# Absorbed query weights formed with the key weights stationary, rotary weights split earlier and kept in DRAM

## The diff under test

Four things are edited. `absorb` is split: `absorb_raw` multiplies with the key weights as the stationary side (two heads on the two column halves, 192 moving columns), ScalarE copies the result to SBUF (`mraw`), and `absorb` turns it with transposes into the layout used before. The rotary weights are loaded and split in batches 5 and 6 (numbered from 0; the last subtraction may run into 7), their halves saved to a scratch in DRAM and loaded back once the last projections are done. VectorE copies an attention output to its place (`o_out`) behind the maximum of the next group's scores, instead of at the end of the present group. The orders of the second attention change on three engines.

```diff
+            def rope_load(c):
+                sp.dma_start(rope_raw[c][:], A["wqr"][c]).then_inc(s_rope_raw[c], 16)
+            def rope_save(c):
+                sp.wait_ge(s_rope_low, c + 1)
+                sp.dma_start(rope_scratch[0, c], bits(rope_hi[c])).then_inc(s_rope_saved, 16)
+                sp.dma_start(rope_scratch[1, c], bits(rope_lo[c][:])).then_inc(s_rope_saved, 16)
             def follow(b, par):
+                if left(b) == 2:
+                    rope_load(0)
+                    rope_load(1)
+                if left(b) == 1:
+                    sp.wait_ge(s_rope_saved, 64)
+                    rope_load(2)
...
                 if left(b) == 2:
-                    for i in range(2):
-                        sp.dma_start(wrb[i][:], A["wqrb"][:, i * NH // 2:(i + 1) * NH // 2, :]).then_inc(s_wrb, 16)
+                    rope_save(0)
+                    rope_save(1)
...
                     sp.dma_start(wa01[:], A["waT"][:, 0:2, :]).then_inc(s_wa, 16)
+                    rope_save(2)
...
-            sp.dma_start(wra[:], A["wqra"]).then_inc(s_wra, 16)
             sp.wait_ge(s_attended, KV * (B - 1))
+            sp.wait_ge(s_rope_saved, 96)
+            first, second = slice(0, NH // 2), slice(NH // 2, NH)
+            for i, whole in enumerate((wrh, wrl)):
+                for c, r in enumerate((first, second)):
+                    sp.dma_start(bits(whole[:, r, :].rearrange("p h c -> p (h c)")), rope_scratch[i, c]
+                                 ).then_inc(s_wr, 16)
...
             sp.dma_start(wvn[:], A["wvn"]).then_inc(s_wvn, 16)
...
+            wox_low(0, 8)
+            rope_low(2)
+            half_low(0)
+            half_low(1)
             wox_low(8, 12)
...
-                    if not more and g == 2:
-                        rope_high(1)
+                    if left(b) == 2 and g in (1, 2):
+                        rope_high(g - 1)
+                    if left(b) == 1 and g == KV - 1:
+                        rope_high(2)
...
+            def absorb_out(m):
+                act.wait_ge(s_absorb_raw, m + 1)
+                bank = B_S if m % 2 == 0 else B_O
+                for i in range(2):
+                    act.copy(mraw[m][:, 2 * i:2 * i + 2, :],
+                             ps[:, bank + i, 0:2 * QL].rearrange("p (a q) -> p a q", a=2)).then_inc(s_absorb_out, 1)
...
+                    if g >= 2:
+                        o_out(b, g - 2)
+                    elif not first:
+                        o_out(b - 1, g + 2)
...
-                    if g > 0:
-                        o_out(b, g - 1)
-                    elif not first:
-                        o_out(b - 1, KV - 1)
...
-            for p in range(EARLY):
-                combined_low(p)
             rope(0)
...
+            for q in range(1, 5):
+                rope(q)
             mask(0)
             mask(1)
+            for p in range(EARLY):
+                combined_low(p)
...
+            def absorb_raw(m):
                 bank = B_S if m % 2 == 0 else B_O
-                if m >= 2:
+                if m == 0:
+                    pe.wait_ge(s_wqb, 32)
+                    pe.wait_ge(s_exps, KV * B)
+                elif m == 1:
+                    pe.wait_ge(s_placed, OPIECES * KV * B)
+                else:
                     pe.wait_ge(s_absorbed_low, 2 * (m - 1))
-                for i in range(first, last):
-                    h = 8 * m + i
-                    pe.matmul(ps[:, bank, KL * i:KL * i + KL], wqb[:, h, 0:P], wkn[:, h, :], start=True, stop=True)
-                    mm = pe.matmul(ps[0:QB, bank + 1, KL * i:KL * i + KL], wqb[:, h, P:QL], wkn[:, h, :],
-                                   start=True, stop=True)
+                for i in range(4):
+                    o = ps[:, bank + i // 2, QL * (i % 2):QL * (i % 2) + QL]
+                    for odd in range(2):
+                        h = 8 * m + 2 * i + odd
+                        mm = pe.matmul(o[KL * odd:KL * odd + KL], wkn[:, h, :], wqb[:, h, :], start=True, stop=True)
+                mm.then_inc(s_absorb_raw, 1)
+            def absorb(m):
+                bank = B_S if m % 2 == 0 else B_O
+                pe.wait_ge(s_absorb_out, 2 * m + 2)
+                for i in range(4):
+                    pe.transpose(ps[:, bank, P * i:P * i + P], mraw[m][:, i, 0:P], ident[:])
+                    tr = pe.transpose(ps[0:QB, bank + 1, P * i:P * i + P], mraw[m][:, i, P:QL], ident[:])
+                tr.then_inc(s_absorbed, 1)
...
             turn(1, B_PROJ, 0, 1)
-            pe.wait_ge(s_wqb, 32)
-            pe.wait_ge(s_placed, OPIECES * KV * B)
-            absorb(0)
+            absorb_raw(0)
+            absorb_raw(1)
             latents(0)
             turn(1, B_PROJ, 1, 2)
+            absorb(0)
             absorb(1)
             latents(1)
+            absorb_raw(2)
+            absorb_raw(3)
+            turn_queries(0)
             absorb(2)
-            turn_queries(0)
             turn_queries(1)
+            absorb(3)
+            pe.wait_ge(s_wr, 16 * 8)
+            pe.wait_ge(s_latT_high, 2)
+            pe.wait_ge(s_latT_low, 2)
+            queries(0)
+            turn_keys()
+            for q in range(1, 5):
+                queries(q)
+            latent_scores(0)
             for p in range(EARLY):
                 combine(p)
-            pe.wait_ge(s_rope_low, 4)
-            pe.wait_ge(s_latT_high, 2)
-            pe.wait_ge(s_latT_low, 2)
-            queries(0)
-            turn_keys()
-            queries(1)
-            queries(2)
-            pe.wait_ge(s_combined_low, EARLY)
-            absorb(3)
-            queries(3)
-            queries(4)
-            latent_scores(0)
             for q in range(5, NQUAD):
                 queries(q)
...
+            combine(10)
             pe.wait_ge(s_weighted_low, 4)
-            for t in range(TT):
-                for n in range(3):
-                    product(0, t, (0, 3, 6)[n], (3, 6, HP)[n])
-                    combine(10 + 3 * t + n)
+            product(0, 0, 0, 4)
+            combine(11)
+            product(0, 0, 4, HP)
+            combine(12)
             weighted(1)
+            for n in range(3):
+                product(0, 1, (0, 3, 6)[n], (3, 6, HP)[n])
+                combine(13 + n)
```

More of the change, by code:

```diff
@@ L53 @@
 NPAIR = NH // 2
+RC = NH // 2 * ROPE
 NQUAD = NH // 4
@@ L117, in build @@
         xs = sb("xs", [P, TT, D])
-        (xnT,), (xh,), (wrb0,) = overlay("r_xn", 4096, [("xnT", [P, KC, TOK], F32)],
-                                         [("xh", [P, KC, TOK], F32R)], [("wrb0", [QB, NH // 2, ROPE], F32)])
+        (xnT,), (xh,), (rope0,), (rope0l,) = overlay(
+            "r_xn", 4096, [("xnT", [P, KC, TOK], F32)], [("xh", [P, KC, TOK], F32R)],
+            [("rope0", [P, RC], F32)], [("rope0l", [P, RC], F32R)])
         ident = sb("ident", [P, P])
@@ L135, in build @@
             [("qsn", [P, NPAIR, TOK], F32), ("ptm", [P, 4, 512], F32)])
-        (wq,), (kt1, v1, qc1, vlst), (wah, wal, was), (wo3, wf16, wf), (wc3,) = overlay(
+        (wq,), (kt1, v1, qc1, vlst), (wah, wal, was, mraw1, mraw2), (wo3, wf16, wf), (wc3,) = overlay(
             "r_wq", 32768,
@@ L140, in build @@
              ("vlst", [P, TT, KVD], F32)],
-            [("wah", [P, NH, KL], F32R), ("wal", [P, NH, KL], F32R), ("was", [P, NH, KL], F32R)],
+            [("wah", [P, NH, KL], F32R), ("wal", [P, NH, KL], F32R), ("was", [P, NH, KL], F32R),
+             ("mraw1", [P, 4, QL], F32), ("mraw2", [P, 4, QL], F32)],
             [("wo3", [P, 8, D], F32), ("wf16", [P, KC, D], F16), ("wf", [P, KC, D], F32R)],
@@ L148, in build @@
             [("x3h", [P, KC, TOK], F32R), ("x3l", [P, KC, TOK], F32R)])
-        (hh0, hl0, hh1, hl1), (woxh0, woxr0, wkn, wra), (woxh0_, woxl0, pm, wrl), (wo0,), (wc0,) = overlay(
+        (hh0, hl0, hh1, hl1), (woxh0, woxr0, wkn), (woxh0_, woxl0, pm, wrl), (wo0,), (wc0,) = overlay(
             "r_half", 32768,
@@ L153, in build @@
             [("woxh0", [P, 4, D], F32R), ("woxr0", [P, 4, D], F32),
-             ("wkn", [P, NH, KL], F32), ("wra", [P, NH, ROPE], F32)],
+             ("wkn", [P, NH, KL], F32)],
             [("woxh0_", [P, 4, D], F32R), ("woxl0", [P, 4, D], F32R),
@@ L158, in build @@
         hh, hl = (hh0, hh1), (hl0, hl1)
-        (kt0, v0, xl), (oh, gap0, wvn, wrh), (qlat,), (och,) = overlay(
+        (kt0, v0, xl), (oh, mraw0, gap0, wvn, wrh), (qlat,), (och,) = overlay(
             "r_kv", 32768,
             [("kt0", [HD, 2, KV, KEYS], F32R), ("v0", [P, NV + 1, KVD], F32), ("xl", [P, KC, TOK], F32R)],
-            [("oh", [P, OT, TOK], F32R), ("gap0", [P, 1024], F32), ("wvn", [P, NH, KL], F32),
+            [("oh", [P, OT, TOK], F32R), ("mraw0", [P, 4, QL], F32), ("gap0", [P, 256], F32), ("wvn", [P, NH, KL], F32),
              ("wrh", [P, NH, ROPE], F32R)],
@@ L188, in build @@
         wc = (wc0, wc1, wc2, wc3)
-        (xn,), (wrb1,) = overlay("r_xn2", 4096, [("xn", [P, TT, D], F32)], [("wrb1", [QB, NH // 2, ROPE], F32)])
```

(149 more changed lines are left out.)

4 lines of the change are left out of this document (removed).

## The computation

```
x   = x + cross_attention(layernorm(x), ctx)        # 8 batches, 32 latents + 512 context keys, 16 heads on 4 key heads of 96
x   = x + mla(layernorm(x))                         # 32 heads
      q  = rms(x @ wq_a.T) @ wq_b.T                 # rank 192 -> 32 x (128 plain + 64 rotary)
      kv = x @ wkv_a.T                              # 64 latent + 64 rotary
      scores = (q_nope . k_nope + rope(q_pe) . rope(k_pe)) / sqrt(192), causal, softmax
      out = (probs . v) @ wo.T                      # k_nope and v are rank 64, expanded by wkv_b
x   = x + layernorm(x) @ weight.T + bias
```

## Where the time went without the edit

| | before |
|---|---|
| median of 3 runs | 400.68 us (400.1 to 401.98) |
| profiled execution, own time | 402.57 us |
| its span | 400.8 us |
| TensorE matmuls busy | 370.1 us (92%) |
| VectorE busy | 240.9 us (60%) |
| ScalarE busy | 116.8 us (29%) |
| GpSimd busy | 100.1 us (25%) |
| moved by DMA | 50.96 MB, mean 127 GB/s |

### Its profile

One profiled execution on the slowest core, in us unless ns is written; L12 is line 12 of the kernel. 1 busy time (PEld: TensorE's weight loads), 2 busy tenths in 40 slices (PEclk: granted clock), 3 DMA queues, 4 the chain that ended last, 5 costly groups with the idle time before them and its releaser, 6 DMA issues.

```text
span 400.8 us, 6494 instructions
## 1 busy us (share of the span) xinstructions
PE 370.1 (92%) x2398; PEld 316.0 (79%) x2398; DVE 240.9 (60%) x578; ACT 116.8 (29%) x240; POOL 100.1 (25%) x85
## 2 busy tenths in 40 slices
PE   7999959889999999999999999599897999879695
PEld 4799948888998999989999899488573898345383
DVE  4955337647667657576665564747448537873436
ACT  0432222232231422322313456412233313341400
POOL 3655511221310312214113365800201002330000
PEclk9999987999999999999999999979898989989899
DMA  7997345531433516315244965910914000600001
GB/s 240 382 215 174 94 122 156 120 108 52 122 105 89 144 61 155 105 52 128 99 128 99 360 146 194 406 77 2 394 57 177 2 2 2 263 1 2 0 0 52
DMA packets 27449, 50.96 MB, mean 127 GB/s; under 512 B 9376, under 2 KB 13088, under 8 KB 26016
## 3 DMA queue, kind: packets, MB, share of 16 engines
q1 hardware_dynamic: 26416, 50.21, 40.3%
q10 hardware_dynamic: 1008, 0.41, 0.4%
HBM read 33.96 MB, written 0.92 MB: 87 GB/s over the span
## 4 chain that ended last, share of the span: by engine, by line
PE 80%; DVE 10%; DMA 2%; SPq 2%; ACT 2%; issue 2%; POOL 1%; DVEq 0%; ACTq 0%
PE ps L1059 53%; PE ps L1168 7%; PE ps L1187 4%; PE ps L1220 3%; PE ps L1307 3%; PE ps L1221 2%; PE ps L1170 2%; PE ps L1232 2%; DMA wst<-in_wkT 1%; PE ps L1287 1%; DVE ocl L992 1%; SPq L357 1%; POOL wvl L431 1%; PE ps L1271 1%; PE ps L1272 1%
## 5 line engine op out<-in xcount | busy, mean ns | idle before, releaser
L418 POOL TENSOR_TENSOR hl<-raw,hh 128x512 fp32r<-128x512 f32 x28 | 35.9, 1282 | 129.9 <-DVE hh L738 129.9
L604 ACT COPY pt<-ps 128x512 f32<-128x512 f32 x32 | 18.8, 586 | 91.7 <-PE ps L1170 88.6
L1059 PE MATMUL ps<-wvh,hh 128*128 128x384 f32 x128 | 43.4, 339 | 1.8 <-ACT v L558 1.6
L1059 PE MATMUL ps<-wvl,hh 128*128 128x384 f32 x128 | 43.0, 336 | 0.0
L1059 PE MATMUL ps<-wvh,hl 128*128 128x384 f32 x128 | 42.9, 335 | 0.0
L865 DVE COPY pt<-ps 32x128 f32<-32x128 f32 x32 | 8.9, 279 | 53.4 <-PE ps L1170 53.4
L1059 PE MATMUL ps<-hh,wkh 128*128 128x512 f32 x96 | 38.8, 404 | 1.9 <-POOL hl L418 1.6
L1059 PE MATMUL ps<-hh,wkl 128*128 128x512 f32 x96 | 38.1, 397 | 0.0
L1059 PE MATMUL ps<-hl,wkh 128*128 128x512 f32 x96 | 38.0, 396 | 0.0
L587 ACT ACTIVATE pr<-ps,small 128x544 f32<-128x544 f32 x32 | 22.9, 716 | 49.0 <-DVE small L831 49.0
L1059 PE MATMUL ps<-kt,qc 96*128 96x272 f32 x192 | 33.3, 311 | 3.9 <-DMA kt<-klat 3.9
(11 more groups left out here) (194 smaller groups left out, 795.0 us busy)
## 6 DMA issues: line engine op xcount, KB each, us to landing
raw<-in_ctxT SPq DMA_DIRECT2D x32, 256.0 KB, 4.3
wo<-in_wob SPq DMA_DIRECT2D x4, 2048.0 KB, 7.3
kt<-kst SPq DMA_DIRECT2D x16, 384.0 KB, 3.7
kt<-kst SPq DMA_DIRECT2D x16, 256.0 KB, 3.8
wq<-in_wqT SPq DMA_DIRECT2D x3, 1024.0 KB, 13.9
woxr<-in_woxT SPq DMA_DIRECT2D x3, 1024.0 KB, 7.0
wqb<-in_wqbn SPq DMA_DIRECT2D x1, 3072.0 KB, 10.2
kt<-kst SPq DMA_DIRECT2D x16, 128.0 KB, 3.6
```

Source lines behind the costliest of these rows:

```text
L418: pool.tensor_tensor(hl[par][:, k, :], raw[:, k, :], hh[par][:, k, :], ALU.subtract).then_inc(s_ctx_low, 1)
L604: act.copy(pt[:], ps[:, B_PT, :]).then_inc(s_probsT, 1)
L1059: mm = pe.matmul(o, w, m, start=first and i == 0, stop=last and i == 2)
```

## A guess before measuring

TensorE was taken to bound the kernel from the last output projection to the end. Savings of 7.4 + 1.7 + 1.8 + 3.3 = 14.2 us, less about 1.5 us, gave 388 us, 8 in 10 between 381 and 394.

## Measured

The kernel now needs 4.2% less time.

The changed kernel took 383.62 us (median of 4 runs, 381.03 to 385.31) against 400.39 us (4 runs, 396.81 to 401.98) for the kernel before: ratio 0.9579, 95% interval 0.9532 to 0.9627, or 16.8 us less. The profiled execution took 381.03 us, the fastest of the four, with a span of 378.9 us. The spans of the two profiled executions (400.8 and 378.9 us) lie 21.9 us apart, some 5 us more than the medians, so a comparison of the two traces shows somewhat too much.

The account below looks back on a forecast made before the run.

Parts of the forecast that it names:

- The absorbed weights: Second attention: a group of absorbed weights falls from 4.96 to about 3.1 us, four groups saving 7.4 us.
- The wait of 1.7 us ahead of the latents: Second attention: the new orders fill TensorE's wait of 1.72 us for xnT.
- waits of 1.7, 1.8 and 3.3 us: New orders fill TensorE's waits for xnT, ahead of the second pair of combinations, and the longer one for ocl.
- 1.5 us for a fuller VectorE: After the first scores: four combinations fall among masks and rotations, where VectorE fills up, taking back about 1.5 us.
- no gap to give there: Attention loop: TensorE has no gap to give, so no saving from the loop was summed.
- 6.3 us of waits for pr: Last batch: the new place of the output copies may trim these TensorE waits; no size given for the trim.
- The rotary move: Last batch: rotary splits on ScalarE and GpSimd may eat what the output copies trim; no size given.
- the worst case: Rotary transfers delay batch 7's keys by 15 us and softmax waits double: about 406 us; chance of slower 0.04.

## Looking back

### Why the prediction was right, and which terms were off

The prediction was 388 us (381 to 394) and the kernel took 383.6 us. The main cause of the gain is the new way to form the absorbed weights: put alone into the kernel before, it gave 11.9 us. The direction, the place and this cause were forecast. That the number came so close is partly luck: a slow clock before, which the sum left out, added about 8 us to the gain, and a loss of some 5 us in the attention loop, also left out, took most of that back. The terms:

**The absorbed weights are the main cause.** The claim was that a group of absorbed weights costs TensorE 4.96 us because each of its 32 passes streams only 64 columns behind a weight load, and that the other operand as the stationary side saves 7.4 us in four groups. Put alone into the kernel before, the new form gave 389.0 us, 11.9 us less; the old form put back into the changed kernel gave 394.5 us, 10.9 us more. Those two runs pin it from both sides. The term was under-sized: products were priced from passes of 96-column weights at 0.13 us each, 2.1 us a group, and took 1.4 us; transposes were put at 1.0 and took 0.87 us. A group fell to 2.3 us, and the four groups from 19.6 to about 9.2 us, so the passes alone save 10.4 us. The wait of 1.7 us ahead of the latents went too, as forecast, with the new form alone.

The first latents took 3.92 us there and 2.42 us after, and the last product before the final turn 10.73 and 9.11 us. As an estimate, each stretch's length times the missing share of the clock gives 1.6 + 1.3 + 1.7 + 1.6 + 1.7 = 7.9 us for the five stretches, none of which is in the trace after. It isn't this one trace alone: over a whole execution the mean granted clock was 0.982 to 0.995 in the four runs of the changed kernel and at most 0.978 in the runs on record of the kernel before. The Trainium skill, "TensorE: Matmul & The Clock Gate", Part 1, says that the clock knows two levels, half and full; the traces agree, with 0.50 in one stretch of 5.2 us (the changed kernel with the old form put back) and 1.00 in most others.

**The waits were over-sized, and the orders still mattered.** The forecast filled waits of 1.7, 1.8 and 3.3 us, 6.8 us together, less 1.5 us for a fuller VectorE. The first and the last of them went; the 1.84 us fell to 0.55 us. But 2.1 us of new waits for VectorE appeared ahead of the first queries, and in the product stage a wait of 1.3 us became one of 1.9 us. From the first turn to the end TensorE waited for other engines 10.9 us before and 7.0 us after, so 3.9 us were gained. The 1.5 us were feared where four combinations meet the masks and rotations; there TensorE waited only the 0.55 us. What VectorE cost lay elsewhere. Still the orders are worth more than these 3.9 us once the absorbed weights are fast: with the new absorb alone the kernel took 389.0 us, with all of the new second attention and the old loop 379.1 us, 9.8 us less. In the traces of these two, 4.5 us lie between the first turn and the sixth group of queries, where combinations standing ahead of the queries had waited 4.33 us and then run at the low clock, and 4.3 us from the second scores on. Of these 8.8 us about 5.3 are waits and, as an estimate from the stretches at 0.72 and 0.83, about 3.4 the clock behind them. The two spans also differ by 2.3 us in the loop, which is the same program in both, so that much is spread between runs. With the old product order alone the waits of 4.6 us for ocl came back and the median rose by 2.0 us, though the intervals of the two overlap.

**The loop was judged neutral and was not.** The prediction said that TensorE has no gap to give there, and hoped that copying the attention outputs behind the next maximum might trim 6.3 us of waits for pr (the scaled probabilities), which it placed in the last batch. Only 5.0 us of them lie there; 1.2 us lie in the first batches. The step that failed is the copies: with that placing alone undone the kernel took 377.1 us, 6.5 us less by the medians (3.6 by the ratios to the kernel before). The copies delay the cast that releases a GpSimd subtraction, so that this starts together with the scaling of pr, which then takes 1.56 us instead of 0.94; TensorE waits for it, and the batch grows from 26.2 to 27.1 us. The waits for pr fell only from 6.3 to 5.7 us in total, and without the new placing they are 2.9 us.

**The rotary move is nearly a wash.** It was feared to eat something in the last batch. It removed a wait of 4.1 us in batch 7, where GpSimd's rotary subtraction stretched two VectorE splits to 2.37 and 2.44 us, and it added one of 2.3 us for that batch's keys. Undone alone the kernel took 384.3 us against 383.6; undone beside the old placing, 379.1 against 377.1. Neither difference is resolved. The late keys that were to make the kernel 15 us slower in the worst case did come, 2.3 us late. The 406 us of that case don't follow from its terms: 388 us, 15 us for the late batch and 6.3 us more of waits make about 409.

So the 16.8 us are, by the ratios to the kernel before, about 11.9 from the absorbed weights, about 9.8 from the orders behind them, and about 4.8 given back by the two edits of the loop. These are steps between separate series of runs and carry some 2 us each. Between the two profiled traces the second attention alone is 22.3 us shorter, by the estimates above 10.4 of passes, 7.9 of clock and 3.9 of waits. How much of the clock's share belongs to the absorb groups and how much to the waits is not separated, since the low clock came behind both.

### What to carry to other kernels

Here 32 passes of 64 moving columns took 4.96 us for eight heads, and 32 passes of 192 columns, with the operands swapped, 2.82 us for sixteen. So where the moving side is short, price the swap of the two sides, transposes included, before anything else, and look at the granted clock of the stage behind it, which may be part of the price. A copy moved into a gap of VectorE isn't free when it delays what the bottleneck waits for, or makes it meet a GpSimd operation; look at which durations change with the partner beside them. When several edits come together, undo each alone: the sum here hid one that cost between 3.6 and 6.5 us.

### What the hardware showed that was not expected

The scaling of pr (128x544, fp32) took 0.50 us alone, 1.08 us when it started half a microsecond behind a 1.29 us subtraction of GpSimd, and 1.57 us when it started 0.02 us behind one. In both cases it ends 0.3 us behind GpSimd's end. The Trainium skill, "SBUF — State Buffer", section "SBUF: two separate sides", says that VectorE, in its two-port modes or with two inputs from SBUF, and GpSimd share one pair of ports as an exclusive lock held for a whole instruction. These three durations agree with it, though no run shows in which mode the scaling ran.

TensorE's clock fell to half behind the old absorb groups with no idle time ahead of it in the trace: with the old form in the changed kernel TensorE was busy 10.60 of 10.60 us from 295.8 us on, and the 5.2 us that followed ran at 0.50. With the new form the clock stayed at 1.00 in this stage. Why these passes are followed by a fall isn't shown by these runs. Nor does a wait of one length always bring the low clock: the same wait of 1.91 us ahead of a combination in the product stage was followed by a mean of 0.59 (350 to 358 us) with the old form, and by 1.00 in the changed kernel.

A group of the new products is faster than its passes suggested: 32 passes of 192 columns, two heads on the two column halves, took 2.82 us, 0.088 us each, where 128 columns with 96-column weights took 0.13 us each.
